# One ring of eight groups for x and the result in the message stage of a graph network

**Trace summary.** One profiled execution on the slowest core, in us unless ns is written; L12 is line 12 of the kernel. 1 busy time (PEld: TensorE's weight loads), 2 busy tenths in 40 slices (PEclk: granted clock), 3 DMA queues, 4 the chain that ended last, 5 costly groups with the idle time before them and its releaser, 6 DMA issues. The chain is left out here.

```text
span 3920.6 us, 88822 instructions
## 1 busy us (share of the span) xinstructions
PE 3201.3 (82%) x20610; PEld 2464.5 (63%) x20610; DVE 3213.0 (82%) x10124; ACT 2434.3 (62%) x5010; POOL 2472.7 (63%) x2399
## 2 busy tenths in 40 slices
PE   0011113999999996899999999999999999999993
PEld 0011112777777774788888887677777777777772
DVE  3877775777676676888888885599999999999997
ACT  0025564444444443788888887367887778878787
POOL 3014444777777773778787875576666676667662
PEclk9999999999999997999999999999999999999996
DMA  2037775555555554788888885667777777777773
GB/s 58 4 121 258 260 262 178 155 151 151 154 151 152 152 151 149 262 297 298 295 300 295 299 296 209 202 195 233 231 233 227 231 234 231 232 229 230 231 229 116
DMA packets 463553, 817.56 MB, mean 209 GB/s; under 512 B 67930, under 2 KB 95320, under 8 KB 463340
## 3 DMA queue, kind: packets, MB, share of 16 engines
q1 hardware_dynamic: 423900, 762.39, 58.4%
q0 software_dynamic: 38752, 53.67, 6.6%
q10 hardware_dynamic: 800, 0.40, 0.0%
HBM read 532.71 MB, written 308.98 MB: 215 GB/s over the span
## 5 line engine op out<-in xcount | busy, mean ns | idle before, releaser
L1789 POOL DMA_INDIRECT att_rows<-h,att_slot_src x588 | 700.9, 1192 | 217.9 <-issue 140.6
L1075 POOL DMA_INDIRECT conv_rows<-messages,conv_slot_src x588 | 638.3, 1086 | 219.5 <-issue 163.5
L1798 POOL TENSOR_TENSOR att_scaled<-att_n1n,k_g_row 128x512 f32<-128x512 f32 x196 | 251.2, 1281 | 290.6 <-ACT att_n1n L1917 275.0
L1134 ACT ACTIVATE conv_o_out<-conv_o_ps,k_conv_b 128x512 f32<-128x512 f32 x196 | 134.7, 687 | 476.0 <-PE conv_o_ps L1103 476.0
L795 POOL TENSOR_SCALAR msg_y_out<-msg_x_in,msg_inverse,msg_offset 128x128 f32<-128x128 f32 x196 | 163.8, 850 | 374.5 <-DVE msg_offset L757 374.5
L1917 ACT ACTIVATE att_n1n<-att_n,att_small,att_guess 128x128 f32<-128x128 f32 x784 | 339.7, 484 | 2.7 <-DVE att_small L2092 2.7
L1930 ACT ACTIVATE att_out_sb<-att_n,att_small,att_guess 128x128 f32<-128x128 f32 x784 | 338.8, 486 | 1.2 <-DVE att_small L2092 1.1
L1024 DVE SCALAR_TENSOR_TENSOR conv_s_in<-conv_y_in,conv_sum_ps 128x512 f32<-128x512 f32 x196 | 134.7, 687 | 243.3 <-DMA conv_y_in<-messages 243.3
L811 PE MATMUL msg_edges<-msg_ones,msg_hot 96*128 96x1 bf16 x588 | 46.9, 172 | 326.4 <-DVE msg_hot L738 326.4
L1392 POOL TENSOR_SCALAR emb_x_out<-emb_mixed,emb_small 128x128 f32<-128x128 f32 x392 | 223.3, 578 | 135.4 <-DVE emb_small L1356 135.4
L1401 POOL TENSOR_TENSOR emb_x_biased<-emb_x_out,k_bt_row 128x512 f32<-128x512 f32 x196 | 249.3, 1272 | 71.8 <-DVE emb_x_out L1365 70.3
(11 more groups left out here) (218 smaller groups left out, 10300.5 us busy)
## 6 DMA issues: line engine op xcount, KB each, us to landing
msg_x_in<-in_x SPq DMA_DIRECT2D x49, 1024.0 KB, 7.2
messages<-msg_y_out SPq DMA_DIRECT2D x49, 1024.0 KB, 5.1
conv_y_in<-messages SPq DMA_DIRECT2D x196, 256.0 KB
outT<-conv_o_out SPq DMA_DIRECT2D x196, 256.0 KB, 2.1
emb_x_in<-in_x SPq DMA_DIRECT2D x196, 256.0 KB, 2.8
emb_o_in<-outT SPq DMA_DIRECT2D x196, 256.0 KB, 2.9
x<-emb_x_biased SPq DMA_DIRECT2D x196, 256.0 KB
h<-emb_h_out SPq DMA_DIRECT2D x196, 256.0 KB, 2.1
```

The lines of the kernel that those rows point to most:

```text
L1075: pool.indirect_dma_start(out=rows[:, s.slot, t, :], out_offset=None, in_=y, in_offset=bass.IndirectOffsetOnAxis(ap=slot_src[:, s.slot, t: ...
L1789: pool.indirect_dma_start(out=rows[:, s.slot, c, :], out_offset=None, in_=h, in_offset=bass.IndirectOffsetOnAxis(ap=slot_src[:, at:at + 1] ...
L1798: pool.tensor_tensor(scaled[:, b], n1n[:, b], k["g2_row"][:].unsqueeze(1).to_broadcast([P, TILES, D]), ALU.mult).then_inc(scaled_ready, 1)
```

**Starting point.**

| | us |
|---|---|
| time, median of 3 runs (3,922.83 to 3,925.7) | 3,923.36 |
| time of the profiled execution | 3,922.36 |
| its span | 3,920.6 |
| VectorE busy (82% of the span) | 3,213.0 |
| TensorE busy (82%) | 3,201.3 |
| first load of the message stage issued, at | 242.92 |
| last stores of the stage issued, between | 629.90 and 648.78 |
| first load of the next stage issued, at | 655.33 |

**Computes.**

```python
def _layer_norm(x, g, b):
    mu = jnp.mean(x, axis=-1, keepdims=True)
    var = jnp.mean(jnp.square(x - mu), axis=-1, keepdims=True)
    return g * (x - mu) * jax.lax.rsqrt(var + EPS_LN) + b

deg = jax.ops.segment_sum(jnp.ones_like(col, dtype=x.dtype), col, num_segments=n)
dinv = jnp.where(deg > 0, jax.lax.rsqrt(jnp.maximum(deg, 1.0)), 0.0)
norm = dinv[row] * dinv[col]
h = x @ w
msg = h[row] * norm[:, None]
agg = jax.ops.segment_sum(msg, col, num_segments=n)
```

**Patch.** The two rings of four groups (x_in and y_out) become one ring of eight, `rows`, of the same total size. The applies write over what they read. A load waits for the store of the group eight back in place of the applies of the group four back; the applies wait for no store. The store stands six groups behind the load in SyncE's program in place of three. The loops of all engines are unrolled over eight slots, and the small tables keep four entries (KEPT). In the hunks left out x_in becomes rows, or s.slot becomes s.slot % KEPT, or RING becomes DEEP as the length of the unrolled loop.

```diff
@@ -634,11 +634,11 @@
 
     X, Y = by_group(x), by_group(y)
     ON_ACT = 12
+    DEEP, KEPT = 8, 4
     PIECES = 4
     with ExitStack() as stack:
         m = Memory(nc, stack, "msg")
-        x_in = m.sb("x_in", [P, RING, GROUP, D])
-        y_out = m.sb("y_out", [P, RING, GROUP, D])
+        rows = m.sb("rows", [P, DEEP, GROUP, D])
         stats = m.sb("stats", [P, 2, GROUP, 6])
         totals = m.sb("totals", [P, 4, 2, GROUP])
         gaps = m.sb("gaps", [P, 2, GROUP])
@@ -648,7 +648,7 @@
         hot = m.sb("hot", [P, 2, RING, CHUNKS, P], BF16)
         ones = m.sb("ones", [P, 1], BF16)
         edges = m.ps("edges", [P, 2, 512])
-        x_loaded, y_stored = m.sems("x_loaded", RING), m.sems("y_stored", RING)
+        x_loaded, y_stored = m.sems("x_loaded", DEEP), m.sems("y_stored", DEEP)
         (ones_ready, hot_ready, edges_counted, degree_ready, measured, totalled, gapped, squared, scaled, widened, packed_ready,
          rooted, inverted, shifted, offset_ready, act_applied, pool_applied, passed) = (
             m.sem(n) for n in ("ones_ready", "hot_ready", "edges_counted", "degree_ready", "measured", "totalled", "gapped",
@@ -660,19 +660,18 @@
             @block.sync
             def _(sp):
                 def load(s):
-                    if late(s, RING):
-                        sp.wait_ge(act_applied, s.u - RING + 1)
-                        sp.wait_ge(pool_applied, s.u - RING + 1)
-                    sp.dma_start(by_quarter(x_in[:, s.slot]), X[s.u]).then_inc(x_loaded[s.slot], 16)
+                    if late(s, DEEP):
+                        sp.wait_ge(y_stored[s.slot], s.lap * 16)
+                    sp.dma_start(by_quarter(rows[:, s.slot]), X[s.u]).then_inc(x_loaded[s.slot], 16)
 
                 def store(s):
                     sp.wait_ge(act_applied, s.u + 1)
                     sp.wait_ge(pool_applied, s.u + 1)
-                    sp.dma_start(Y[s.u], by_quarter(y_out[:, s.slot])).then_inc(y_stored[s.slot], 16)
-
-                over_units(sp, groups, [(0, load), (3, store)], RING)
+                    sp.dma_start(Y[s.u], by_quarter(rows[:, s.slot])).then_inc(y_stored[s.slot], 16)
+
+                over_units(sp, groups, [(0, load), (6, store)], DEEP)
                 for slot, q in enumerate(y_stored):
-                    sp.wait_ge(q, len(range(slot, groups, RING)) * 16)
+                    sp.wait_ge(q, len(range(slot, groups, DEEP)) * 16)
 
             @block.vector
             def _(dve):
@@ -684,14 +683,14 @@
                                 dve.wait_ge(scaled, s.u - 1)
                         each = GROUP // PIECES
                         for t in range(piece * each, (piece + 1) * each):
-                            last = dve.bn_stats(stats[:, s.slot % 2, t, :], x_in[:, s.slot, t, :])
+                            last = dve.bn_stats(stats[:, s.slot % 2, t, :], rows[:, s.slot, t, :])
                         if piece == PIECES - 1:
                             last.then_inc(measured, 1)
                     return run
 
                 def total(s):
 
-                    b, c = s.slot % 2, s.slot
+                    b, c = s.slot % 2, s.slot % KEPT
                     dve.wait_ge(measured, s.u + 1)
                     if late(s, 4):
                         dve.wait_ge(shifted, s.u - 3)
...
@@ -743,23 +742,23 @@
                     if late(s, 4):
                         dve.wait_ge(act_applied, s.u - 3)
                         dve.wait_ge(pool_applied, s.u - 3)
-                    dve.reciprocal(inverse[:, s.slot], of_group(k["roots"], s)).then_inc(inverted, 1)
+                    dve.reciprocal(inverse[:, s.slot % KEPT], of_group(k["roots"], s)).then_inc(inverted, 1)
 
                 def shift(s):
 
                     dve.wait_ge(inverted, s.u + 1)
-                    dve.scalar_tensor_tensor(offset[:, s.slot], totals[:, s.slot, 0], -0.5, inverse[:, s.slot, 0],
+                    dve.scalar_tensor_tensor(offset[:, s.slot % KEPT], totals[:, s.slot % KEPT, 0], -0.5, inverse[:, s.slot % KEPT, 0],
                                              ALU.mult, ALU.mult).then_inc(shifted, 1)
-                    dve.tensor_copy(of_group(k["dinv"], s), inverse[:, s.slot, 1])
+                    dve.tensor_copy(of_group(k["dinv"], s), inverse[:, s.slot % KEPT, 1])
 
                 def lift(s):
                     dve.wait_ge(shifted, s.u + 1)
-                    dve.tensor_tensor(offset[:, s.slot], offset[:, s.slot], inverse[:, s.slot, 1], ALU.add).then_inc(offset_ready, 1)
+                    dve.tensor_tensor(offset[:, s.slot % KEPT], offset[:, s.slot % KEPT], inverse[:, s.slot % KEPT, 1], ALU.add).then_inc(offset_ready, 1)
 
                 def program(counted, first):
                     over_units(dve, groups, [(2, invert), (1, total), (0, measure(0)), (2, shift), (1, square), (1, counted),
                                              (0, measure(1)), (2, lift), (1, widen), (0, measure(2)), (1, pack),
-                                             (0, measure(3))] + first, RING)
+                                             (0, measure(3))] + first, DEEP)
 
                 dve.memset(ones[:], 1.0).then_inc(ones_ready, 1)
                 with dve.If(k["is_regular"]):
@@ -775,28 +774,24 @@
 
                 def apply(s):
                     act.wait_ge(offset_ready, s.u + 1)
-                    if late(s, RING):
-                        act.wait_ge(y_stored[s.slot], s.lap * 16)
                     for t in range(ON_ACT):
-                        last = act.activation(y_out[:, s.slot, t, :], x_in[:, s.slot, t, :], ACT.Identity, bias=offset[:, s.slot, t:t + 1],
-                                              scale=inverse[:, s.slot, 0, t:t + 1])
+                        last = act.activation(rows[:, s.slot, t, :], rows[:, s.slot, t, :], ACT.Identity, bias=offset[:, s.slot % KEPT, t:t + 1],
+                                              scale=inverse[:, s.slot % KEPT, 0, t:t + 1])
                     last.then_inc(act_applied, 1)
 
-                over_units(act, groups, [(1, root), (2, apply)], RING)
+                over_units(act, groups, [(1, root), (2, apply)], DEEP)
 
             @block.gpsimd
             def _(pool):
                 def apply(s):
                     pool.wait_ge(offset_ready, s.u + 1)
-                    if late(s, RING):
-                        pool.wait_ge(y_stored[s.slot], s.lap * 16)
                     pool.sem_inc(passed, 1)
                     for t in range(ON_ACT, GROUP):
-                        last = pool.tensor_scalar(y_out[:, s.slot, t, :], x_in[:, s.slot, t, :], inverse[:, s.slot, 0, t:t + 1],
-                                                  offset[:, s.slot, t:t + 1], ALU.mult, ALU.add)
+                        last = pool.tensor_scalar(rows[:, s.slot, t, :], rows[:, s.slot, t, :], inverse[:, s.slot % KEPT, 0, t:t + 1],
+                                                  offset[:, s.slot % KEPT, t:t + 1], ALU.mult, ALU.add)
                     last.then_inc(pool_applied, 1)
 
-                over_units(pool, groups, [(2, apply)], RING)
+                over_units(pool, groups, [(2, apply)], DEEP)
 
             @block.tensor
             def _(pe):
```

More of the change, by code:

```diff
@@ L731, in pack @@
                     dve.wait_ge(widened, s.u + 1)
-                    dve.tensor_tensor(packed[:, b, 0], packed[:, b, 1], totals[:, s.slot, 1], ALU.mult).then_inc(packed_ready, 1)
+                    dve.tensor_tensor(packed[:, b, 0], packed[:, b, 1], totals[:, s.slot % KEPT, 1], ALU.mult).then_inc(packed_ready, 1)
                 def one_hot(s):
@@ L819, in _ @@
                     pe.wait_ge(ones_ready, 1)
-                    over_units(pe, groups, [(0, count)], RING)
+                    over_units(pe, groups, [(0, count)], DEEP)
 def add_messages(nc, k, y, sums, chunks, edge_net=None):
```

**After the run.** New time over old: 1.0159, so slower.

The changed kernel takes 3,985.82 us (median of 4, 3,979.54 to 3,993.33) against 3,923.1 (3,922.52 to 3,925.7): 1.0159 times, interval 1.014 to 1.0178, so slower by 63 us (1.6%). The profiled executions have spans of 3,920.6 and 3,991.6 us.

| stretch of the profiled execution | before, us | after, us | difference |
|---|---|---|---|
| message stage, its first load to the next stage's first | 412.4 (242.92 to 655.33) | 314.3 (242.79 to 557.09) | -98.1 |
| convolution and embedding | 1,792.3 (to 2,447.6) | 1,792.2 (to 2,349.3) | -0.1 |
| attention and the two short stages behind it | 1,473.0 (to 3,920.6) | 1,642.3 (to 3,991.6) | +169.3 |

The account below looks back on a forecast made before the run. The ring of four was taken to bound the message stage. With the new ring 49 groups cost 8 x 6.0 + 41 x 6.3 = 306 us against 387, a gain of 81, giving 3,842 us, range 3,826 to 3,872.

Parts of the forecast that it names:

- The change acts only in the stage that makes the messages: Message stage, 49 groups, each 1 MB in and 1 MB out: the only stage the change was said to affect.
- The old ring is the bound: Message stage: loads wait for the apply two groups back; a turn of 15.9 us carries two groups, about 8 us each.
- A group will take 6.3 us, 6.0 for the first eight: Message stage, new ring: larger of VectorE 5.9 and DMA 6.2 us, taken as 6.3; first eight loads run ahead freely.
- The tail stays as it was: End of the message stage, until the last store lands: unchanged, as older stores drain while the last groups are worked.
- It would end slower if a store in the fuller queue took 17 us to land: Message stage: two groups then take at least 17 us, 8.5 each, kernel about 3,945 us; chance of slower 0.02.
- 0.96 for faster: Whole kernel: chance 0.96 of being faster by over 0.2%, with 0.02 within and 0.02 slower.

**Why the prediction was wrong.**

The prediction was 3,842 us, a gain of 81; measured were 3,985.8, a loss of 63. **The main cause:** the change made VectorE's code for the message stage longer, and so moved the attention stage's loop in VectorE's program to a place where each of its 19 jumps back costs 8.9 us, 169 us in the profiled execution (8.4 and 160 by the medians of the runs). With 198 instructions that never run put ahead of that loop, the changed kernel takes 3,826.2 us; with 54 of them in the kernel before, that one takes 4,080.6.

- *"The change acts only in the stage that makes the messages."* This step failed. By what the stages do it was true: convolution and embedding took 1,792.3 and 1,792.2 us. But the diff also changed the length of an unrolled loop, from four slots to eight, in a program that stands twice on VectorE. VectorE's program grew by 824 instructions ahead of the attention loop, the prediction put the effect on later stages at nothing, and the attention and the two short stages behind it took 1,642.3 us in place of 1,473.0.
- *The old ring is the bound: a load waits for an apply, and 8 us pass for each group.* Right. With loads freed from it a group takes 5.9 to 6.0 us, and VectorE's waits for x fell from 103.3 us to the 5.5 of the first load.
- *A group will take 6.3 us, 6.0 for the first eight, by the fuller of VectorE at 5.9 and DMA at 6.2.* Mis-sized by a little: a group took 5.9 us. The DMA engines moved 351 GB/s in a full stretch, not 337, so 2.10 MB take 6.0 us; VectorE, busy 49.74 of 50 us and never waiting for a load after the first, set the pace. The stage gained 98 us, not 81. With the loop moved to a harmless place by 198 instructions that never run, the changed kernel takes 3,826.2 us.
- *The tail stays as it was.* Right: from the last statistics to the next stage's first load 20.6 us passed before (634.7 to 655.33) and after (536.5 to 557.09).
- *It would end slower if a store in the fuller queue took 17 us to land.* The slower side came, but not this way; a store landed in 5.4 us in the median, before in 5.1. The time given for it was off as well: 49 groups at 8.5 us in place of 7.9 would add 29 us and give 3,953 us, not 3,945.
- *0.96 for faster.* Too sure: it weighed the limits of one stage and left out that all later loops of VectorE would move in its program.

How sure the mechanism is: a "place" is the number of instructions ahead of the attention loop in VectorE's compiled program. That the place alone decides is shown by six kernels that differ from the one before, or from the changed one, only in code that never runs. That the pause is a fetch of instructions is shown by the queue that carries them: it had 1 record of 8 KB before and 74 after in the same 960 us of the attention stage, and each of the 19 pauses of the changed kernel ends 1.9 to 2.0 us after such a record begins. That a block holds 128 instructions is shown by two things that agree. A record of 8 KB is 128 instructions of 64 bytes each. And in two kernels the pause is split, one with 116 instructions added to the kernel before and the changed one without VectorE's never executed copy of the message stage: its second part stands at places 3,136 and 3,008, exactly 128 apart. That a loop is free while it lies in three such blocks and pays when it touches a fourth fits all eight programs, but was formed after five of the runs and tested ahead by one alone. That the pauses bring the clock down is shown too: in the loop's 19 laps with a jump TensorE's clock was at 0.50 for 191 us, in the kernel before never, and with nothing but the 54 instructions added to that one for 178 us. How much of the 8.9 us a jump the clock costs is not shown, as no run held the clock up; an estimate from these rows is at most 5 us, half of 191 us over 19 jumps.

The Trainium skill, Runtime: NRT & Kernel Launch, Instruction fetch mechanics, says that an engine's sequencer holds two blocks of 256 instructions, fetches the next in order, and stalls on a taken branch whose target has left them. The stall is what this case shows, 4.3 to 7.4 us of it a jump. The size of the blocks is not: by blocks of 256 the loop that begins 5 places earlier than in the kernel before could stall only if a border lay within those 5 places; then the loops that begin 55 and 117 places later would lie in two blocks and run free, and both stalled. Blocks of 128, as measured here, agree with all runs, and the measurement decides.

**What to carry to other kernels.**

An edit that changes how far a loop is unrolled, or adds code that never runs, moves every later loop of that engine. Not each of them pays: VectorE's loops in the convolution and the embedding, of at most 196 instructions, moved by the same 824, and these stages kept their time (1,792.3 and 1,792.2 us). The loop of 346 paid. Before crediting or blaming the edit, cut both traces into stages and compare those that it does not touch. A wait on "issue" ahead of the first instruction of a loop, as many times as the loop jumps back, is the sign, and a block of never executed instructions ahead of the loop is a cheap test and, until the next edit, a cure: here it turned 63 us lost into 99 us gained. And the engine's own busy time in a group is a good first guess of the period once loads lead far enough: here VectorE's 5.9 us foretold the stage better than 6.3 us, a margin for a full queue, did.

**What the hardware showed that was not expected.**

- VectorE's loop of 346 instructions jumps back at no cost in four of eight programs that differ in the number of instructions ahead of it, and with 4.3 to 7.4 us of standing still in the other four; 5 places in the program (3,011 and 3,006) decide between nothing and 7.4 us. The borders that the pauses show lie at places 3,008 and 3,136, 128 instructions apart.
- A pause of VectorE of 4.5 us on average let TensorE stand still, and TensorE's granted clock then fell to 0.50, for 10 us a jump on average, in a loop where it is otherwise at 1.00. The jump cost 8.4 us in all by the medians of the runs; with 7.2 to 7.4 us of pause it cost about 11.5 (221 and 218 us over 19 jumps).
- Loads and stores of 1 MB each, issued in turn, ran side by side at 351 GB/s in a full stretch of 50 us, with the hardware queue at 98.3% of the DMA engines' time between 280 and 540 us, and a load's landing grew only from 7.2 to 7.6 us in the median.
